# Sums of the rotary parts on GpSimd and second-tile scores by halves of the queries, in a fused attention, feed-forward and expert kernel

## The chip, the cores and the metric

The kernel runs on the eight cores of one Trainium2 chip. Each core takes two of the sixteen sequences (256 tokens, 128 features) and works alone; there is no traffic between cores. The time is the device time of the slowest core in microseconds. TensorE is written PE, VectorE DVE, ScalarE ACT, GpSimd POOL and SyncE SP.

## The reference, cut to what matters

`_L0_ffn_ref` has two layers. Each normalises queries and keys per head, rotates them, attends locally, and runs a gated feed-forward:

```python
x0n = layernorm(x)
for l in range(2):
    q, k, v = heads(shift_token(x) @ wqkv[l])          # 8 heads of 64
    q, k = l2norm(q) * qs[l], l2norm(k) * ks[l]
    q = q * cos * scale + rotate_half(q) * sin * scale
    k = k * cos / scale + rotate_half(k) * sin / scale
    # windows of 64 tokens: a query sees its own window and the one before it,
    # and only keys from query - 64 up to the query itself
    o = softmax(mask(8 * q @ k.T)) @ v
    x = x + o @ wo[l]
    h = layernorm(shift_token(x)) * lg + lb
    a, g = split(h @ w1[l] + b1)
    x = x + (a * gelu(g)) @ w2[l] + b2
```

To this are added a fast-weight branch, and then, on the normalised sum, an attention with three softmaxes (one of them over the 64 largest scores) and a mixture of eight experts with two chosen per token. All are computed in fp32 or in fp32 split into two parts.

## The kernel before

A core holds two sequences, called strands a and b in the order lists, each as two tiles of 128 tokens (t = 0 and t = 1). A sequence owns four PSUM banks, `bank[:, 0..3]`. The work is cut into beats, such as `("qk", l, t)`, `("turn", l, t)` and `("sim", l, t)`; `layer_beats` lists those of a layer, and each engine runs its part of a beat in its own `beat` function. `TURNS` holds one string for each engine. Every letter takes the next beat of a strand: a and b are the two sequences' layers, e, f and g the fast-weight branch, p and q the top-k attention, m and n the experts, w the weight splits. So the strings are an order written out by hand or by a planner, one queue for each engine, and semaphores join them.

The path around the change, for one layer and sequence:

- `qk`: PE projects queries and keys of a tile into two banks. ACT squares them (L506), and for the first tile copies the queries to `bufB` (L509).
- `norm`: DVE sums the squares (L753, L755). For the first tile it then multiplies the unscaled queries by the cosine table into `bufC` (`cos_part`, L642 with `tab_cos`), and POOL by the sine table into `bufA` (`sin_part`, L390). `unit`: DVE does a Newton step on the inverse root (L662 to L664, with `newt`) and scales what is in PSUM into `bufB`. `rot`: cosine and sine parts of the rest.
- `turn` (t = 2u + h): u is the tile, h = 0 queries, h = 1 keys. PE transposes four blocks of `bufC`, then four of `bufA` onto the same PSUM columns (L937), which adds the two parts. ACT copies the bank to `qkT` (L520).
- `sim`: scores of tile t, for four pairs of heads; heads of a pair lie on the two halves of 64 partitions. In the second tile each query needs its own window and the one before, kept in the layout [own of the first half or previous of the second, and the other way]. DVE takes maxima (L785), ACT exponentials (L530, L527).
- `turn_p`, `pv`, `mean`, `turn_o`, `wo`: transposes of the weights (L933), product with v (`vmix` and `v`), division (L799), transposes and output projection. `ln`, `ln_out`, `gate`, `product`, `down` are the feed-forward; POOL makes the low part of its input (L422).

All matrix products have line L930. In between, POOL splits weights into two parts (L394). SP and POOL issue the loads; POOL's three large loads (L397 to L399) come ahead of its first beat.

Of the kernel before, what the change touches and what calls it, by code (L numbers as in the profile page):

```python
# [47 lines left out]
def layer_beats(l):  # L48
# [36 lines left out]
           "m": (0, MIXTURE), "n": (1, MIXTURE), "w": (0, SPLITS)}  # L85

TURNS = {
    "PE": "aaaaabbaaaaeaabaaaaaaaaaaaaaaabbaaaabbbbaaaaaaabbaaaaabbbfafbabbbbaaabbbbbbbabbbbbbbffbbbbaabbbbbaaaaaagaabagabaaababbggaaaaaaabaaaaaaabbabbbbaaabbaaaaabbbabbbbbabbbaaabbbbabbbbbbbbbbababbbbbpbpmmmmmmmbmbmmbbbmmmmbmbmqqmmnnnnnmnnnnnmnnnnmmmnnnnnmnnnnmmppppppppppppnnnnmmmmmnnnnqqqqqqqqqqqqmppppnpqqqqmmnnpqmqnabeemnwwwwwwwwwwwwwwww",
    "DVE": "aabbaaaaaaaabbaaaaaaaeebbaaaaaaaaaaaaaaabbaaaaaaaebbaaaaabbfffaabbbbbabbbbbbbbbbbbbbbaafbbbbbbbaaaaaabbbbbaagggbbaaaaagbaaaaaaabbaaaaaaaabbaaaaaaabbbbaaaabbabbbbbbbbbbbaabaabbbbbbbbabbbbbbbaambbbbmmbppppmmmmmmbbbbbpmmmmpbbnnnqqqpmmmmppnnnnnnpnnnnqqqmmmmnnnnpppqmmmmqnnnnqqnnnnqqqmmmmppppnnnnqqqqnnnnmmmmpppqqqmmmnnnwwwwwwwwwwwwwwww",
    "Activation": "aabaaabeaaaaaabaaabaaaaaaaaaaaaabaaaaaaaaeaaaaabbbbbbaabbfbaaabbbbbbaabbbbbbbabbbbbbbbaabbbbbaabbaaaagaababbaaaaabbaaaaaaaababbaaaaaaaaaaaabbbbbbaabbbabbbbbbaabbbbbbbbaaabbbbbbbaabbbbbmbbppbmmmmbbmmmmmbbbmbmmmbnqqmnnnnnmmmmnnnnnnnnmmmppppppppppnnnnnnnnmnppmmmmnnnnqqqqqqqqqqppmmmmnnnqqqqnpppqqmmmqnnnabefffgggpqmmnnwwwwwwwwwwwwwwww",  # L90
    "Pool": "aaaaaaaaaaaabbbbbbbbwwwbbbbaaaaaaaaaaaaaaaaaaaaaaaaaaaaaaaawwwwaaaaaaaaaaaaabbbbbbbbbbbbbbbbbbbbbbbbbbbbbbbbwwwbbbbbbbbbbbbbaaaaaaaaaaaaaaaaaaaaaaaaaaaaaaaawwwwwwaaaaapbbbbbbbbbbbbbbbbbbbbbbbbbbbbbbbbbbbbbppppppppppppppqqqqqqqqqqqqqqqaabbeeeffffggggpppppqqqqqmmmmmmmmmmmmmmmmmmmmmmmmmmmmmmmmmmmmnnnnnnnnnnnnnnnnnnnnnnnnnnnnnnnnnnnn",
}


# [8 lines left out]
def build(nc, x_d, out_d, w):  # L103
    ctx = ExitStack()
    with ctx:
# [160 lines left out]
        combT_done combT_ready b2_done acc0_ready at_done at_ready wo_done att_added out_ready""".split()  # L266
        g = {n: sem(n) for n in names}

        names = """qk_done qk_sq qc_ready qkn_ready qkr_ready qn_ready u_ready r_ready qkT_done qkT_ready
        v_done v_ready sim_done max_ready p_ready pT_done pT_ready o_done o_ready oT_done oT_ready  # L270
        mlp_product mlp_sum hnT_ready gelu_ready
        hi_ready lo_ready h2_ready
# [15 lines left out]
        def half(l, t, h):  # L288

            return 2 * (TILES * l + t) + h + 1  # L290
# [67 lines left out]
        def _(pool):  # L358
# [26 lines left out]
            def sin_part(l, s, t, part):  # L385
# [15 lines left out]
            def beat(s, name, a, t):  # L401
                j = TILES * s + t
                if name == "split_qkv":
                    pool.wait_ge(loaded["wqkv1"], 16)
                    pool.wait_ge(loaded["wqkv1_hi"], 16)
                    n = slice(INNER * t, INNER * (t + 1))
                    split_weight(wqkv1_hi[:, n], wqkv1_lo[:, n], wqkv1[:, n])
                if name == "split_w1":
                    pool.wait_ge(loaded["w1"], 16)
                    pool.wait_ge(loaded["w1_hi"], 16)  # L410
                    n = slice(HALF * t, HALF * (t + 1))
                    split_weight(w1_hi[:, a, n], w1_lo[:, a, n], w1[:, a, n])
                if name == "split_up":
                    pool.wait_ge(loaded["m_w1"], 16)
                    pool.wait_ge(loaded["m_w1_hi"], 16)
                    split_weight(m_w1_hi[:, a], m_w1_lo[:, a], m_w1[:, a])
                if name == "load_w2":
                    pool.wait_ge(weights_split, N_SPLITS)
                    nc.gpsimd.dma_start(m_w2[:], w["m_w2"]).then_inc(loaded["m_w2"], 16)
                if name == "ln_out":  # L420
                    pool.wait_ge(gs["hnT_ready"][s], a + 1)
                    nc.gpsimd.tensor_tensor(x_lo[:, s, AT:], hnT[:, s], x_hi[:, s, AT:].bitcast(F32), ALU.subtract  # L422
                                            ).then_inc(gs["lo_ready"][s], 1)
                if name == "y":
                    pool.wait_ge(g["yT_ready"], s + 1)
                    link(nc.gpsimd.tensor_copy(x_hi[:, s, AT:], yT[:, s]))
                    nc.gpsimd.tensor_tensor(x_lo[:, s, AT:], yT[:, s], x_hi[:, s, AT:].bitcast(F32), ALU.subtract
                                            ).then_inc(gs["lo_ready"][s], 1)
                if name == "norm" and t == 0:
                    pool.wait_ge(tab_ready, a + 1)  # L430
                    pool.wait_ge(gs["qc_ready"][s], a + 1)

                    pool.wait_ge(gs["qkn_ready"][s], unit(a, t))
                    sin_part(a, s, t, 0).then_inc(gs["r_ready"][s], 1)
                if name == "rot":
                    if t == 1:
                        pool.wait_ge(gs["qn_ready"][s], scaled(a, t, 0))
                        sin_part(a, s, t, 0).then_inc(gs["r_ready"][s], 1)
                    pool.wait_ge(gs["qn_ready"][s], scaled(a, t, 1 if t else 0))
                    sin_part(a, s, t, 1).then_inc(gs["r_ready"][s], 1)  # L440
                if name == "scores":
                    pool.wait_ge(gs["raw_ready"][s], t + 1)
                    pool.nop(nofuse=True)
                    if t == 1:
                        nc.gpsimd.tensor_copy(csc[j][:, 0:P], raw[j][:, 0:P])
                    nc.gpsimd.tensor_tensor(csc[j][:, tok(t)], raw[j][:, tok(t)], causal, ALU.add).then_inc(gs["cm_ready"][s], 1)
                if name == "sparse":

                    j = TILES * s + a
                    pool.wait_ge(gs["top_ready"][s], a + 1)  # L450
                    link(nc.gpsimd.tensor_tensor(wrk[j], wrk[j], raw[j][:, 0:S], ALU.subtract))
                    pool.nop(nofuse=True)
                    link(nc.gpsimd.tensor_scalar(wrk[j], wrk[j], 0.0, None, ALU.is_lt))
                    nc.gpsimd.tensor_tensor(wrk[j], wrk[j], raw[j][:, 0:S], ALU.mult).then_inc(gs["sp_ready"][s], 1)
# [473 lines left out]
        def _(pe):  # L928
# [26 lines left out]
            def beat(s, name, a, t):  # L955
# [72 lines left out]
                if name == "turn":  # L1028
                    u, h = divmod(t, 2)
                    if u == 0:  # L1030
                        pe.wait_ge(gs["v_ready"][s], unit(a, h))
                    pe.wait_ge(gs["u_ready"][s], half(a, u, h))
                    parts = [buf[:, TILES * s + u, HEADS * h:HEADS * (h + 1)].rearrange("p a b -> p (a b)") for buf in (bufC, bufA)]

                    for k, part in enumerate(parts):
                        if k == 1:
                            pe.wait_ge(gs["r_ready"][s], half(a, u, h))
                        for i in range(4):
                            last = turn_onto(bank[:, 2 * u + h, tok(i)], part[:, tok(i)], start=(k == 0 and i == 0), stop=(k == 1 and i == 3))
                    last.then_inc(gs["qkT_done"][s], 1)  # L1040
                if name == "sim":
                    pe.wait_ge(gs["qkT_ready"][s], half(a, t, 1))
# [7 lines left out]
                    for i in range(4):  # L1050
                        c, end = i * P, i == 3
                        q = [qkT[64 * h:64 * h + 64, s, i] for h in range(2)]
                        kk = [qkT[64 * h:64 * h + 64, s, 4 + i] for h in range(2)]
                        if t == 0:
                            for h in range(2):
                                last = mm(o[h][:, c:c + P], q[h][:, 0:P], kk[h][:, 0:P], start=False, stop=end)
                        else:


                            for h in range(2):  # L1060
                                mm(o[h][:, c:c + 64], q[h][:, P:2 * P], kk[h][:, P:P + 64], start=False, stop=False)
                            for h in range(2):
                                mm(o[h][0:64, c + 64:c + P], q[h][:, P:P + 64], kk[h][:, 64:P], start=False, stop=end)
                            for h in range(2):
                                last = mm(o[h][64:128, c + 64:c + P], q[h][:, P + 64:2 * P], kk[h][:, P + 64:2 * P], start=False, stop=end)
                    last.then_inc(gs["sim_done"][s], 1)
                if name == "turn_p":
                    u, h = divmod(t, 2)
# [266 lines left out]
```

## Time and profile before

| what | us |
|---|---|
| median of three runs | 197.56 |
| lowest run | 197.07 |
| the profiled execution, its own time | 198.93 |
| span of its slowest core (5) | 197.1 |
| spans of the eight cores | 193.3 to 197.1 |

The span runs from the first to the last instruction of a core. The profile shows one execution. Starts are microseconds from the span's start. A group's mean is the duration of one instruction; matmuls are pipelined, so their durations overlap, and distances between starts tell more than durations.

### The profile page before, as it was taken

What the parts mean: (1) busy time and instruction counts of PE and PEld (TensorE: products, weight loads), DVE (VectorE), ACT (ScalarE), POOL (GpSimd) and SP (SyncE); (2) the same over time, 40 slices, a digit from 0 to 9 for tenths busy, and PEclk for the clock granted to TensorE, in tenths of its full rate; (3) what the DMA queues carried; (4) which work ended last, traced back from release to release, by engine and by line L of the source; (5) the groups of instructions that cost most, each with busy time, mean ns of one, the idle gap of its engine ahead of it and who ended that gap; (6) DMA issues with size and microseconds to landing.
All of it is one profiled execution on the core that took longest, in us unless ns stands there. A gap on an engine that the chain in (4) does not pass through costs nothing.

```text
span 197.1 us, 4332 instructions; the slowest of 8 cores (193.3 to 197.1 us)
## 1 busy us (share of the span) xinstructions
PE 179.0 (91%) x1576; PEld 151.2 (77%) x1576; DVE 144.6 (73%) x480; ACT 123.8 (63%) x305; POOL 61.0 (31%) x74
## 2 busy tenths in 40 slices
PE   0495979999979999999999989999999999999994
PEld 0242558587858897778777878889999999999993
DVE  2389898687668997489888258597598999965813
ACT  3256746566598677698575596468537556459650
POOL 0267524305450343710540771001030074063000
PEclk9998897999999999999999699999999999999999
DMA  6998992002009202000020007400000000000001
GB/s 134 291 308 276 328 344 85 0 0 57 0 3 319 111 0 56 3 0 3 2 54 5 0 0 239 190 2 3 0 0 3 2 0 3 0 0 7 0 0 53
DMA packets 5396, 14.20 MB, mean 72 GB/s; under 512 B 461, under 2 KB 3327, under 8 KB 4991
## 3 DMA queue, kind: packets, MB, share of 16 engines
q1 hardware_dynamic: 4511, 7.66, 12.7%
q0 software_dynamic: 576, 5.68, 8.8%
q10 hardware_dynamic: 288, 0.59, 1.2%
q8 instruction: 12, 0.20, 0.4%
q14 instruction: 9, 0.07, 0.1%
HBM read 12.60 MB, written 0.26 MB: 65 GB/s over the span
## 4 chain that ended last, share of the span: by engine, by line
PE 72%; DVE 9%; ACT 8%; issue 4%; DMA 4%; POOL 2%; SPq 0%; DVEq 0%; POOLq 0%
PE ps L930 58%; PE ps L933 7%; PE ps L937 7%; DMA x<-x 4%; ACT ge L568 2%; DVE qk_n L753 2%; ACT qkT L520 2%; DVE bufB L642 1%; ACT L570 1%; POOL bufA L390 1%; ACT bufB L530 1%; DVE stats L670 1%; DVE xn L683 1%; DVE bufC L642 1%; DVE newt L662 1%
## 5 line engine op out<-in xcount | busy, mean ns | idle before, releaser
L390 POOL TENSOR_TENSOR bufA<-bufB,tab_sin 128x512 f32<-128x512 f32 x16 | 21.1, 1330 | 46.9 <-DVE bufB L642 28.0
L602 ACT ACTIVATE qkT<-ps,small 128x256 f32<-128x256 f32 x64 | 25.6, 482 | 12.3 <-PE ps L930 12.2
L930 PE MATMUL ps<-m_w,qkT 128*128 128x128 f32 x256 | 31.2, 276 | 0.0
L930 PEld LDWEIGHTS ps<-m_w,qkT 128*128 128x128 f32 x256 | 29.9, 192 | 0.2
L930 PE MATMUL ps<-x_hi,m_w_hi 128*128 128x256 f32 x64 | 19.6, 307 | 0.0
L930 PE MATMUL ps<-x_hi,m_w_lo 128*128 128x256 f32 x64 | 17.9, 280 | 0.0
L930 PE MATMUL ps<-x_lo,m_w_hi 128*128 128x256 f32 x64 | 17.9, 280 | 0.0
L930 PE MATMUL ps<-wqkv,hT 128*128 128x512 f32 x24 | 15.1, 763 | 2.2 <-DMA wqkv<-in_wqkv 1.6
L930 PEld LDWEIGHTS ps<-qkT 64*128 64x128 f32 (+1 forms) x256 | 12.4, 163 | 5.3 <-issue 3.4
L933 PE MATMUL ps<-ident,bufB 128*128 128x128 f32 x104 | 16.1, 289 | 0.2 <-ACT bufB L530 0.2
L930 PE MATMUL ps<-qkT 64*64 64x64 f32 (+2 forms) x256 | 15.7, 273 | 0.0
L642 DVE TENSOR_TENSOR bufB<-ps,ssq 128x256 f32<-128x256 f32 (+1 forms) x28 | 14.7, 537 | 0.8
L933 PEld LDWEIGHTS ps<-ident,bufB 128*128 128x128 f32 x104 | 12.5, 148 | 3.1 <-DVE bufB L642 1.0
L785 DVE TENSOR_REDUCE ssq<-ps 128x4 f32<-128x512 f32 x16 | 10.9, 683 | 4.5 <-PE ps L930 4.4
L520 ACT COPY qkT<-ps 128x512 f32<-128x512 f32 x16 | 9.2, 586 | 6.4 <-PE ps L937 6.4
L539 ACT COPY bufC<-ps 128x512 f32<-128x512 f32 x16 | 8.9, 590 | 6.7 <-PE ps L933 6.7
L647 DVE MATCH_REPLACE8 bufB<-top,bufB 128x256 f32<-128x256 f32 x32 | 12.9, 409 | 0.2 <-issue 0.2
L930 PEld LDWEIGHTS ps<-x_hi,m_w_hi 128*128 128x128 f32 x64 | 12.1, 189 | 0.3
L930 PEld LDWEIGHTS ps<-x_hi,m_w_lo 128*128 128x128 f32 x64 | 12.1, 189 | 0.1
L930 PEld LDWEIGHTS ps<-x_lo,m_w_hi 128*128 128x128 f32 x64 | 12.1, 188 | 0.0
L647 DVE MAX8 top<-bufB 128x8 f32<-128x256 f32 x32 | 11.9, 413 | 0.0
L530 ACT ACTIVATE bufB<-ps,ssq,q_factor 128x128 f32<-128x128 f32 x32 | 11.8, 466 | 0.0
(201 smaller groups left out, 429.5 us busy)
## 6 DMA issues: line engine op xcount, KB each, us to landing
m_w_hi<-in_m_w POOLq DMA_DIRECT2D x1, 2048.0 KB, 17.2
m_w<-in_m_w SPq DMA_DIRECT2D x1, 2048.0 KB, 9.1
m_w<-in_m_w POOLq DMA_DIRECT2D x1, 2048.0 KB, 11.2
vmix<-v SPq DMA_DIRECT2D x8, 130.0 KB, 2.4
m_w<-in_wqkv SPq DMA_DIRECT2D x1, 768.0 KB, 21.4
wqkv_hi<-in_wqkv POOLq DMA_DIRECT2D x1, 768.0 KB, 11.1
m_w<-in_w SPq DMA_DIRECT2D x1, 684.0 KB, 12.6
w_hi<-in_w POOLq DMA_DIRECT2D x1, 684.0 KB, 9.3
```

The source lines that it names most:

```text
L390: return nc.gpsimd.tensor_tensor(bufA[:, j, hs].rearrange("p h (a n) -> p h a n", a=2), halves[:, :, ::-1], tab, ALU.mult)
L520: nc.scalar.copy(qkT[:, s, 4 * h:4 * h + 4, tok(i)], bank[:, 2 * i + h, :].rearrange("p (b n) -> p b n", n=P)).then_inc(gs["qkT_ready"][s], 1)
L530: last = nc.scalar.activation(bufB[:, j, rows].rearrange("p a b -> p (a b)")[:, k * P:(k + 1) * P], bank[:, 2 * i + h, P * k:P * k + P], A ...
L539: nc.scalar.copy(bufC[:, TILES * s + i, HEADS * h:HEADS * (h + 1)].rearrange("p h n -> p (h n)"), bank[:, 2 * i + h, :]).then_inc(gs["pT_r ...
L568: nc.scalar.activation(ge[0:n, s, c, :], src, ACT.Gelu, bias=b1g[0:n, a, c:c + 1]).then_inc(gs["gelu_ready"][s], 1)
L602: last = nc.scalar.activation(hbuf[:, s, a % 2, 2 * t + i, :], bank[:, 1 - t, S * i:S * (i + 1)], ACT.Relu, bias=m_b1[:, a, 2 * t + i:2 * ...
L642: return nc.vector.tensor_tensor(out, a, b, op)
L647: return op(*args, **kw)
L785: link(nc.vector.tensor_reduce(ssq[:, j, cols], sim, AX_X, ALU.max))
L930: return nc.tensor.matmul(out, a, b, start=start, stop=stop, skip_group_check=shared)
L933: return nc.tensor.transpose(out, a, ident[:])
L937: return nc.tensor.matmul(out, a, ident[:], start=start, stop=stop, is_transpose=True, skip_group_check=shared)
```

## The change

Three things are changed. POOL, behind the sine part of the first tile's queries, waits for DVE's cosine part and adds the two into `bufA`; `turn` with t = 0 then waits for this sum and transposes only the four blocks of `bufA`. A new semaphore, `qsum_ready`, carries it, and the count in `r_ready` is adapted. The scores of the second tile are computed by halves of the queries: each half of 64 queries takes all of its 128 keys in one product, for the first half with its two key windows exchanged in order. And the four strings of `TURNS` have a new order of the same beats; of each the start is shown.

```diff
-    "PE": "aaaaabbaaaaeaabaaaaaaaaaaaaaaabbaaaabbbbaaaaaaabbaaaaabbbfafbabbbbaaabb...
-    "DVE": "aabbaaaaaaaabbaaaaaaaeebbaaaaaaaaaaaaaaabbaaaaaaaebbaaaaabbfffaabbbbb...
-    "Activation": "aabaaabeaaaaaabaaabaaaaaaaaaaaaabaaaaaaaaeaaaaabbbbbbaabbfbaaa...
-    "Pool": "aaaaaaaaaaaabbbbbbbbwwwbbbbaaaaaaaaaaaaaaaaaaaaaaaaaaaaaaawwwwaaaaaaa...
+    "PE": "aaabbaabaaaaaaaaeaaaaaaaaabbbbbbaaaaaaaaaaaaaabbafaaaaabbbabfabbbabaaff...
+    "DVE": "aabbaaaaaaaabbaaeeaaaaabbaaaaaaaaaaaaaaaeaaaaaaabbbbaaaaabbfffaabbbba...
+    "Activation": "aabaabaaaaaaaaababeaaaaaeaaaaaaaaaaaaaaaabaaaaabbbbbbaabbbfaaa...
+    "Pool": "aaaaaaaaaaaabbbbbbbbwwwbbbbaaaaaaaaaaaaaaaaaaaaaaaaaaaaaaawwwwaaaaaaa...
...
+            def add_queries(j):
+
+                return nc.gpsimd.tensor_tensor(bufA[:, j, 0:HEADS], bufA[:, j, 0:HEADS], bufC[:, j, 0:HEADS], ALU.add)
...
                     pool.wait_ge(gs["qkn_ready"][s], unit(a, t))
-                    sin_part(a, s, t, 0).then_inc(gs["r_ready"][s], 1)
+                    link(sin_part(a, s, t, 0))
+                    pool.wait_ge(gs["u_ready"][s], half(a, t, 0))
+                    add_queries(j).then_inc(gs["qsum_ready"][s], 1)
...
-                    pe.wait_ge(gs["u_ready"][s], half(a, u, h))
-                    parts = [buf[...] for buf in (bufC, bufA)]
+                    if t == 0:
+                        pe.wait_ge(gs["qsum_ready"][s], a + 1)
+                    else:
+                        pe.wait_ge(gs["u_ready"][s], half(a, u, h))
+                    parts = [buf[...] for buf in ((bufA,) if t == 0 else (bufC, bufA))]
 
                     for k, part in enumerate(parts):
                         if k == 1:
-                            pe.wait_ge(gs["r_ready"][s], half(a, u, h))
+                            pe.wait_ge(gs["r_ready"][s], scaled(a, u, h if u else 0))
...
                             for h in range(2):
-                                mm(o[h][:, c:c + 64], q[h][:, P:2 * P], kk[h][:, P:P + 64], start=False, stop=False)
+                                mm(o[h][0:64, c:c + P], q[h][:, P:P + 64], kk[h][:, 64:P + 64].rearrange("p (b n) -> p b n", n=64)[:, ::-1],
+                                   start=False, stop=end)
                             for h in range(2):
-                                mm(o[h][0:64, c + 64:c + P], q[h][:, P:P + 64], kk[h][:, 64:P], start=False, stop=end)
-                            for h in range(2):
-                                last = mm(o[h][64:128, c + 64:c + P], q[h][:, P + 64:2 * P], kk[h][:, P + 64:2 * P], start=False, stop=end)
+                                last = mm(o[h][64:128, c:c + P], q[h][:, P + 64:2 * P], kk[h][:, P:2 * P], start=False, stop=end)
```

The parts of the new order that the prediction speaks of, as sequences of beats (strand, name, layer and t). PE before: `a sim 01, a turn_p 00, a turn_p 01, b qk 01`; after: `a sim 01, b qk 01, b v 00, a turn_p 00, a turn_p 01`. PE before: `b sim 01, b turn_p 00, b turn_p 01, a qk 10`; after: `a qk 10, b sim 01, b turn_p 00`; and likewise `b qk 10` ahead of `a sim 11`. PE at the start before: `a qk 00, a qk 01, b turn_x`; after: `a qk 00, b turn_x, a qk 01`. DVE before: `a norm 10, f down, b mean 02, b mean 03, a unit 10`; after: `a norm 10, b max 02, b max 03, b mean 00, b mean 01, a unit 10`, and `b norm 10, a max 12, a max 13, a mean 10, a mean 11, b unit 10`; and `e fw_norm` stands ahead of `a max 00`. ACT before: `b exp 10, a ln_out 10`; after: `a ln_out 10, b exp 10`.

## Rows read from the trace of the kernel before

**Rows 1.** The page: busy time by engine, and the granted clock in 40 slices.

```profile
PE 179.0 (91%) x1576; PEld 151.2 (77%) x1576; DVE 144.6 (73%) x480; ACT 123.8 (63%) x305; POOL 61.0 (31%) x74
...
PEclk9998897999999999999999699999999999999999
```

**Rows 2.** The list of cores: span and mean granted clock of two of them.

```profile
core 5: 197.1 us, clock 0.974
core 6: 194.1 us, clock 1.000
```

**Rows 3.** Stretches: length, busy time (count) by engine, clock, DMA share, GB/s.

```profile
56.43:74.16 17.73, 17.56 (x197) 14.59 (x195) 15.93 (x41) 13.75 (x32) 4.54 (x4) 1.00 0.33 120
82.86:102.15 19.29, 19.25 (x209) 16.14 (x208) 17.30 (x43) 15.18 (x33) 5.29 (x5) 1.00 0.04 10
...
160.00:170.00 10.00, 10.00 (x90) 10.00 (x89) 9.74 (x39) 5.09 (x16) 4.46 (x8) 1.00 0.01 2
```

**Rows 4.** Timeline of PE, scores and turns: start, length, engine, line, count.

```profile
58.10 2.64 PE L930 MATMUL ps<-qkT 64*128 64x64 f32 x48
60.68 1.09 PE L933 MATMUL ps<-ident,bufB 128*128 128x128 f32 x8
...
77.16 1.16 PE L930 MATMUL ps<-qkT 64*128 64x128 f32 x16
78.25 0.44 PE L937 MATMUL ps<-ident,xn 128*128 128x128 f32 x2
...
82.42 0.60 PE L937 MATMUL ps<-ident,bufC 128*128 128x128 f32 x4
82.85 0.60 PE L937 MATMUL ps<-ident,bufA 128*128 128x128 f32 x4
```

**Rows 5.** Timeline of PE, products with v on the two column halves.

```profile
40.34 0.22 PE L930 MATMUL ps<-vmix,bufC 128*64 128x65 f32 x1
40.35 0.22 PE L930 MATMUL ps<-v,bufC 128*64 128x65 f32 x1
40.40 0.22 PE L930 MATMUL ps<-vmix,bufC 128*64 128x65 f32 x1
```

**Rows 6.** Timeline of POOL's sine parts, and one turn of PE.

```profile
15.74 1.30 POOL L390 TENSOR_TENSOR bufA<-bufB,tab_sin 128x512 f32<-128x512 f32 x1
...
24.36 1.55 POOL L390 TENSOR_TENSOR bufA<-bufB,tab_sin 128x512 f32<-128x512 f32 x1 [0.35 <-DVE qk_n L755]
...
66.59 1.57 POOL L390 TENSOR_TENSOR bufA<-bufB,tab_sin 128x512 f32<-128x512 f32 x1 [9.44 <-DVE qk_n L755]
69.75 1.27 POOL L390 TENSOR_TENSOR bufA<-bufB,tab_sin 128x512 f32<-128x512 f32 x1 [1.60 <-DVE bufB L642]
73.34 0.60 PE L937 MATMUL ps<-ident,bufC 128*128 128x128 f32 x4
```

**Rows 7.** Timeline of DVE: Newton steps, cosine parts, and items after waits.

```profile
15.93 1.15 DVE L642 TENSOR_TENSOR newt<-newt,qk_n 128x16 f32<-128x16 f32 x1
...
20.31 0.17 DVE L642 TENSOR_TENSOR newt<-newt,qk_n 128x16 f32<-128x16 f32 x1
...
24.10 2.36 DVE L642 TENSOR_TENSOR bufC<-bufB,tab_cos 128x512 f32<-128x512 f32 x2
...
59.29 0.48 DVE L825 TENSOR_SCALAR xT<-ps,small 128x256 f32<-128x256 f32 x1 [0.67 <-ACT x_hi L573]
...
77.37 1.28 DVE L642 TENSOR_TENSOR bufC<-bufB,tab_cos 128x512 f32<-128x512 f32 x2
...
88.93 0.69 DVE L785 TENSOR_REDUCE ssq<-ps 128x4 f32<-128x512 f32 x1 [0.70 <-PE ps L930]
...
110.70 0.69 DVE L785 TENSOR_REDUCE ssq<-ps 128x4 f32<-128x512 f32 x1 [3.05 <-PE ps L930]
```

**Rows 8.** Chain that ended last, cores 5 and 6, scores and gate: start, length.

```profile
107.38 5.50 PE ps L930 x59
...
105.30 4.48 PE ps L930 x59
```

More of the change, by code:

```diff
@@ L87 @@
 TURNS = {
-    "PE": "aaaaabbaaaaeaabaaaaaaaaaaaaaaabbaaaabbbbaaaaaaabbaaaaabbbfafbabbbbaaabbbbbbbabbbbbbbffbbbbaabbbbbaaaaaagaabagabaaababbggaaaaaaabaaaaaaabbabbbbaaabbaaaaabbbabbbbbabbbaaabbbbabbbbbbbbbbababbbbbpbpmmmmmmmbmbmmbbbmmmmbmbmqqmmnnnnnmnnnnnmnnnnmmmnnnnnmnnnnmmppppppppppppnnnnmmmmmnnnnqqqqqqqqqqqqmppppnpqqqqmmnnpqmqnabeemnwwwwwwwwwwwwwwww",
-    "DVE": "aabbaaaaaaaabbaaaaaaaeebbaaaaaaaaaaaaaaabbaaaaaaaebbaaaaabbfffaabbbbbabbbbbbbbbbbbbbbaafbbbbbbbaaaaaabbbbbaagggbbaaaaagbaaaaaaabbaaaaaaaabbaaaaaaabbbbaaaabbabbbbbbbbbbbaabaabbbbbbbbabbbbbbbaambbbbmmbppppmmmmmmbbbbbpmmmmpbbnnnqqqpmmmmppnnnnnnpnnnnqqqmmmmnnnnpppqmmmmqnnnnqqnnnnqqqmmmmppppnnnnqqqqnnnnmmmmpppqqqmmmnnnwwwwwwwwwwwwwwww",
@@ L90 @@
-    "Activation": "aabaaabeaaaaaabaaabaaaaaaaaaaaaabaaaaaaaaeaaaaabbbbbbaabbfbaaabbbbbbaabbbbbbbabbbbbbbbaabbbbbaabbaaaagaababbaaaaabbaaaaaaaababbaaaaaaaaaaaabbbbbbaabbbabbbbbbaabbbbbbbbaaabbbbbbbaabbbbbmbbppbmmmmbbmmmmmbbbmbmmmbnqqmnnnnnmmmmnnnnnnnnmmmppppppppppnnnnnnnnmnppmmmmnnnnqqqqqqqqqqppmmmmnnnqqqqnpppqqmmmqnnnabefffgggpqmmnnwwwwwwwwwwwwwwww",
-    "Pool": "aaaaaaaaaaaabbbbbbbbwwwbbbbaaaaaaaaaaaaaaaaaaaaaaaaaaaaaaaawwwwaaaaaaaaaaaaabbbbbbbbbbbbbbbbbbbbbbbbbbbbbbbbwwwbbbbbbbbbbbbbaaaaaaaaaaaaaaaaaaaaaaaaaaaaaaaawwwwwwaaaaapbbbbbbbbbbbbbbbbbbbbbbbbbbbbbbbbbbbbbppppppppppppppqqqqqqqqqqqqqqqaabbeeeffffggggpppppqqqqqmmmmmmmmmmmmmmmmmmmmmmmmmmmmmmmmmmmmnnnnnnnnnnnnnnnnnnnnnnnnnnnnnnnnnnnn",
+    "PE": "aaabbaabaaaaaaaaeaaaaaaaaabbbbbbaaaaaaaaaaaaaabbafaaaaabbbabfabbbabaaffabbbbbbbaabbbbbbbbbbbaaaaaagbbbbbaabagabaaababbggbaaaaaaabbaaaaaaaaaaabbbbbbaaaaabbbabbbbbabbbaaabbbbabbbbbbbbbbababbbbpbpmmbmmmmmbmbmmbbbmmmmbmbmmmqqmnnnnmnnnnnnnmmnmnnnmnnnppppppppppppnmmmnnnmmmnnnnnmmqqqqqqqqqqqqppppnnnmmnqqqqnpnnpqmqnabeemnwwwwwwwwwwwwwwww",
@@ new lines @@
+    "DVE": "aabbaaaaaaaabbaaeeaaaaabbaaaaaaaaaaaaaaaeaaaaaaabbbbaaaaabbfffaabbbbafbaabbbbbbbbbbbbbbbaabbbbbbbaaaabbbbbaagggaaaabbabgbbaaaaaaaaaaaaaaabbaaaaaaabbbbaaaabbabbbbbbbbbbbaabaabbbbbbbbabbbbbbbaammmbbbbbpppppmmmmbbmmbbbmmmmppbbnpmmmmpnnqqqqnnnnnnmmmmpqqnnnnpppqqnnnnqmmmmqnnnnmmmmqqqppppnnnnqqqqnnnnnnnnmmmmpppqqqmmmnnnwwwwwwwwwwwwwwww",
+    "Activation": "aabaabaaaaaaaaababeaaaaaeaaaaaaaaaaaaaaaabaaaaabbbbbbaabbbfaaabbbbbaababbbbbbbabbbbbbbbaaabbbbbaaaabbgaababbaaaaabbabaaaaaaabaaaaaaaabaaaaabbbbbbaabbbabbbbbababbbbbbbbaaabbbbbbbaabbbbbmpbbpmbmmmbbmmmmmbbbmbmmmbmqnqmmmnnnnnnnnnnmmmmmppppppppppnnnnnnnnppppmmmnnnmmmmqqqqqqqqqqnnnnnqqqqnnnnppqqmpmmmnnnqabefffgggpqmmnnwwwwwwwwwwwwwwww",
@@ L92 @@
+    "Pool": "aaaaaaaaaaaabbbbbbbbwwwbbbbaaaaaaaaaaaaaaaaaaaaaaaaaaaaaaaawwwwaaaaaaaaaaaaabbbbbbbbbbbbbbbbbbbbbbbbbbbbbbbbwbbbbbbbbbwbbbbaaaaaaaaaaaaaaaaaaaaaaaaaaaaaaaawwwwwwwaaaaabbbbbbbbbbbbbbbbbbbbbbbbbbbbbbbbbbbbbpqqppppppppppppppqqqqqqqqqqqqqaabbeeeffffggggpppppqqqqqmmmmmmmmmmmmmmmmmmmmmmmmmmmmmmmmmmmmnnnnnnnnnnnnnnnnnnnnnnnnnnnnnnnnnnnn",
 }
@@ L267, in build @@
         g = {n: sem(n) for n in names}
-        names = """qk_done qk_sq qc_ready qkn_ready qkr_ready qn_ready u_ready r_ready qkT_done qkT_ready
+        names = """qk_done qk_sq qc_ready qkn_ready qkr_ready qn_ready u_ready r_ready qsum_ready qkT_done qkT_ready
         v_done v_ready sim_done max_ready p_ready pT_done pT_ready o_done o_ready oT_done oT_ready
@@ L1031, in beat @@
                         pe.wait_ge(gs["v_ready"][s], unit(a, h))
-                    pe.wait_ge(gs["u_ready"][s], half(a, u, h))
-                    parts = [buf[:, TILES * s + u, HEADS * h:HEADS * (h + 1)].rearrange("p a b -> p (a b)") for buf in (bufC, bufA)]
+                    if t == 0:
+                        pe.wait_ge(gs["qsum_ready"][s], a + 1)
+                    else:
+                        pe.wait_ge(gs["u_ready"][s], half(a, u, h))
+                    parts = [buf[:, TILES * s + u, HEADS * h:HEADS * (h + 1)].rearrange("p a b -> p (a b)") for buf in ((bufA,) if t == 0 else (bufC, bufA))]
                     for k, part in enumerate(parts):
                         if k == 1:
-                            pe.wait_ge(gs["r_ready"][s], half(a, u, h))
+                            pe.wait_ge(gs["r_ready"][s], scaled(a, u, h if u else 0))
                         for i in range(4):
-                            last = turn_onto(bank[:, 2 * u + h, tok(i)], part[:, tok(i)], start=(k == 0 and i == 0), stop=(k == 1 and i == 3))
+                            last = turn_onto(bank[:, 2 * u + h, tok(i)], part[:, tok(i)], start=(k == 0 and i == 0),
+                                             stop=(k == len(parts) - 1 and i == 3))
                     last.then_inc(gs["qkT_done"][s], 1)
```

## The prediction

> **What bounds the kernel now.** I first read the page of the profile for the busy shares: TensorE (PE) is busy 179.0 of 197.1 us, VectorE (DVE) 144.6, ScalarE 123.8, GpSimd (POOL) 61.0 [rows 1]. Next the list of cores: core 5 is the slowest with 197.1 us at a mean clock of 0.974, core 6 needs 194.1 us at 1.000 [rows 2], so part of what the metric sees is clock, not work. Then the table of stretches: from 160 to 170 us PE is busy 10.00 of 10.00 us, so the expert tail has no gap; in 56.43 to 74.16 and 82.86 to 102.15, where layer 1's queries and keys of one sequence and the attention of the other run, PE is at 99% but DVE at 90% too (15.93 of 17.73, 17.30 of 19.29) [rows 3]. The reader is to see that PE is the bound nearly everywhere after the start, and that a second engine stands right behind it in two stretches of 37 us together. What shortens PE ahead of the tail reaches the end, unless DVE keeps the old pace.
>
> **Scores of the second tile.** The step ("sim", t = 1) now issues, per pair of heads, two products of 64x128 weights and 64 moving columns, then four of 64x64 weights and 64 columns. An fp32 product stands in the trace as two records: 4 x 6 x 2 = 48. They start at 58.10 and the next step at 60.68: 2.58 us. The first tile's scores, 16 records of 64x128 weights and 128 columns, all of one kind, take from 77.16 to 78.25: 1.09 us [rows 4]. In moving columns the two are equal: 16 records in pairs make 8 x 128 = 1024; 48 records, 16 in pairs and 32 in fours, make (8 + 8) x 64 = 1024. The difference, 1.49 us, I put to the eight changes of shape (two for each head pair), 0.19 us each.
>
> After the change there are only 64x64 weights and 128 columns: 4 x 4 x 2 = 32 records, in fours again 1024 columns, with no change of shape inside the step. If fours run side by side as pairs do in the first tile, the step costs 1.09 us. No row shows fours of 128 columns. Nearest for two column halves are the products with v: two records with different moving data start at 40.34 and 40.35, the next pair at 40.40 [rows 5], 0.06 us for 65 columns of both. So column halves overlap there, and row halves in the first tile's scores. The other bound is that the two column halves of one row half follow each other: 2 x 1.09 less a shared run-out, say 2.0 us. The gain per step is between 0.6 and 1.49 us; I take 1.49, as both kinds of overlap have a row. Four such steps: 5.96 us (bounds 2.4 and 5.96). The moving operand with its two halves exchanged has no row on PE; nothing is the lower bound, since the columns are the same, and the last rival prices the upper one.
>
> The Trainium skill has a rule on this, in TensorEngine Tiling, Key Properties: changing the tiling mode drains TensorE, changing only the tile doesn't. By it the step costs what the first tile's scores do; the trace agrees as far as [rows 4] show both.
>
> **First turn of each layer.** Turn 0 issues four transposes from bufC and four from bufA. Four take from 82.42 to 82.85, 0.43 us [rows 4]. Those from bufC go in four places (two sequences, two layers): 1.7 us. PE saves 5.96 + 1.7 = 7.7 us.
>
> **GpSimd's sum.** One 128x512 fp32 operation is added four times. POOL's sine part, of the same size, takes 1.27 us, and up to 1.57 beside DVE; so 1.3 to 1.6 each, 5.2 to 6.4 us of POOL. It runs behind the sine part, waits for that to land and for DVE's cosine part, released by the same signal and shorter. In layer 1 of the first sequence the sine part runs 66.59 to 68.16; the sum would end near 69.6, the next item of POOL's queue comes at 69.75, and the turn at 73.34 [rows 6]: 3.7 us of cover, nothing behind it moves. At the start the sine part runs 15.74 to 17.04, so the sum ends near 18.4 and the next sine part slips 0.3 us, for a turn over 3 us later. The cover is the projections and v; without it a turn would wait 1.3 us. The two new waits on PE replace others.
>
> The sum's real price is on DVE. A Newton step of 128x16 took from 15.93 to 17.08, 1.15 us, ending with POOL's sine part (15.74 to 17.04); the same step took 0.17 at 20.31. And two cosine parts took 2.36 us where POOL's began at 24.36, against 1.28 at 77.37 with POOL idle [rows 6, 7]. So an operation of DVE that meets the sum can lose 0 to 1.3 us. In layer 0, sequence a, Newton follows the norm at once: a coin's toss, 0.4. In sequence b three cosine parts follow: 0.9. In layer 1 the new order puts two "max" and two "mean" items, which read PSUM, between norm and Newton: some 3.9 us (four times 0.69 and two times 0.6), in which sine part and sum (2.9) end: 0. Together 1.3 (bounds 0 and 5.2).
>
> The skill's page SBUF — State Buffer, in SBUF: two separate sides, speaks against the change here: a GpSimd operation and a DVE operation with two SBUF inputs exclude each other for the whole instruction. Rows 6 and 7 agree in kind. By that rule each place is all or nothing, up to 5.2 us.
>
> **New order.** The beats are the same. Layer 1's first projection now stands ahead of the second tile's scores of the other sequence, and ScalarE releases the feed-forward's normalised input ahead of four exponentials near 107 us. At the start PE waits for sequence b's transpose ahead of a's second projection, while ScalarE came to that projection's squares late anyway; I count it zero, between a gain and a loss of 1 us. POOL's loads are issued where they were; two weight splits and a few expert beats trade places in the covered part.
>
> **From PE's 7.7 us to the end.** Up to 50 us: a scores step and two turns, 1.49 + 0.43 + 0.43; DVE's exponentials' maxima come later behind the fast-weight norm, but PE has projection and v to do meanwhile; I keep all 2.35 less the 1.3 of the port, 1.1. From 50 to 80: DVE follows at once, with 0.67 us of idle time before its item at 59.29; 1.9 saved, 0.6 kept. From 80 to 103: DVE waited 0.70 us at 88.93 for these scores, and the projection put ahead feeds it sooner; 1.9 saved, 1.1 kept. From 103 to 118 DVE waits 3.05 us at 110.70 for the scores [rows 7]; the 1.5 is kept. Late in each stretch it is DVE that is late next. The gapless tail passes it on. Sum: 1.1 + 0.6 + 1.1 + 1.5 = **4.3 us**. The profiled execution took 198.93 us (span 197.1), 1.4 over the median of 197.56: by its measure 194.6, against the median 193.3.
>
> **Rivals.**
> 1. PE sets the whole time, and the new order turns DVE's items round it: all 7.7 us, 189.9. For it: PE at 99% in both DVE stretches. Against: DVE at 90%, and the port.
> 2. Column halves follow each other: PE saves 2.4 + 1.7 = 4.1, of which the same share, 4.3 of 7.7, arrives: 2.3 us, 195.3. The skill's TensorE: Matmul & The Clock Gate, Part 3, says that weight loads overlap running products only where row groups differ, and the four share two row groups. Against: rows 5.
> 3. More slow clock. The same 59 records took 5.50 us on core 5 and 4.48 on core 6 [rows 8], and core 5's granted clock dips in that slice, as it does near 18 and 32 us [rows 1]. A dip costs about 1 us. With less PE work and the same DVE chain the gaps grow; two more dips on the slowest core, or as much of the port: 2 us back, 195.3.
> 4. Slower than before: the exchanged halves, or the change of tile, break the stream. At 0.19 us a break, sixteen instead of eight and 1.09 us of columns make 4.1 us a step, 1.5 more than now; four steps cost 6.0, the turns give 1.7 back: up to 4.3 slower, of which 2 to 4 arrive: 200.6. It decides from a step of 3.0 us (2.58 + 1.7 / 4). Against: in the first tile's scores, alternating row halves break nothing.
>
> **Numbers.** Forecast 193.3 (own range 191.3 to 194.7), chance 0.50; rival 1 0.15; rival 2 0.13; rival 3 0.15; rival 4 0.07. Range 189.9 to 196.6: from rival 1 through 2 and 3 with a dip more; it leaves out rival 4 and the outer edges. About 2% can be told from no change: 193.6 and 201.5. Faster: 0.33 of the forecast's 0.50, rival 1's 0.15, 0.06 of rivals 2 and 3: 0.54. Slower by over 2%: 0.02. Within: 0.44.
>
> **What would show it.** The second tile's scores: 32 records in 1.1 us from first to next step (right), 2.0 (rival 2), 3.0 or more (rival 4). Turn 0: four transposes in 0.43 us with no wait for POOL. POOL busy near 66 us, PE near 171. DVE's idle time in the two stretches almost gone, PE with gaps there instead. Wrong would be a step of 1.1 us with a span shorter by 7 (PE alone counts), or by under 3 with more dips, or Newton and cosine parts over 1 us in layer 1.

## The result, and the profile after

The changed kernel takes 196.96 us against 198.37 for the kernel before in the same comparison (the median of 197.56 ahead of the prediction rested on three runs): ratio 0.9946, 95% interval 0.9922 to 0.9971. That is about 1.1 us faster, where 4.3 us were forecast, and outside the stated range. Executions in the slower state, most of them with a whole die at a clock of 0.82 to 0.90, are left out everywhere. TensorE's work fell as costed; the time did not follow.

The page of the profile after, with the busy times:

```profile
span 195.0 us, 4180 instructions; the slowest of 8 cores (193.8 to 195.0 us)
PE 169.2 (87%) x1496; PEld 141.4 (73%) x1496; DVE 148.0 (76%) x480; ACT 124.0 (64%) x305; POOL 66.5 (34%) x78
```

Against [rows 1], PE lost 9.8 us of busy time, of which the slow clock of the core shown before is a part; POOL gained 5.5 for the four sums, and DVE 3.4 though it runs the same 480 instructions. That last number is the one to stop at. The list of cores, read with [rows 2], says where the measured 1.1 us come from:

```profile
core 2: 195.0 us, clock 1.000
core 6: 194.4 us, clock 0.999
```

Core 6 needed 194.1 us at clock 1.000 before [rows 2] and needs 194.4 now. At equal clock this profile shows no gain at all. The eight cores' median span did go from 195.5 to 194.5, but the slower clocks before, 0.974 on the slowest core, have no counterpart now. The other executions agree. Cores with a mean clock of 0.998 or more needed 194.4 us with the change and 194.3 before; but before, 131 of 352 core spans show a mean clock below 0.995, and with the change 2 of 88. The metric takes the slowest core, so by the spans all of the 1.1 us comes from fewer stretches at a lower granted clock (the dips of the prediction), and none of it is less time at full clock.

A measure that leaves out both the clock and the arrival of the inputs is used below: on the cores of a trace with a clock of 0.998 or more, the time from the start of GpSimd's first sine part to the last output projection on PE, as a median. I call it the clean length. It is 173.4 us before (three cores) and 173.8 with the change (eight cores). Its values on the cores of one trace mostly agree within 0.1 us; a step that meets or misses another at the start moves single ones by up to 1 us.

All traces below are read on cores with a clock of 0.999 or 1.000 where nothing else is said. The two edits on PE in the trace after, core 6 (start, length, shape, count, idle time before):

```profile
30.56 0.60 PE L936 MATMUL ps<-bandb,identb 128*128 128x512 bf16 x2 [0.68 <-ACT qkT L526]
31.09 1.10 PE L936 MATMUL ps<-qkT 64*64 64x128 f32 x32
32.13 2.84 PE L936 MATMUL ps<-wqkv,hT 128*128 128x512 f32 x6
...
44.46 0.60 PE L943 MATMUL ps<-ident,bufA 128*128 128x128 f32 x4
44.90 0.60 PE L943 MATMUL ps<-ident,bufC 128*128 128x128 f32 x4
...
59.71 1.10 PE L936 MATMUL ps<-qkT 64*64 64x128 f32 x32
60.75 0.66 PE L939 MATMUL ps<-ident,bufB 128*128 128x128 f32 x4
62.16 0.66 PE L939 MATMUL ps<-ident,bufB 128*128 128x128 f32 x4 [0.76 <-ACT bufB L536]
```

The 32 records of the second tile's scores take from 31.09 to 32.13, 1.04 us, and 1.04 again at 59.71; they took 2.58 [rows 4]. The first turn takes 0.44 us from bufA alone. But PE now stands idle behind ScalarE's exponentials (L536), ahead of the second transposes at 62.16. The stretch from 57 to 74 us on core 6, before and after (length, then busy time of PE, PEld, DVE, ACT, POOL, clock, DMA share, GB/s):

```profile
57.00:74.00 17.00, 17.00 (x192) 14.81 (x192) 14.58 (x39) 12.19 (x30) 5.35 (x4) 1.00 0.34 126
...
57.00:74.00 17.00, 15.63 (x176) 12.72 (x176) 15.32 (x40) 12.71 (x31) 6.09 (x5) 1.00 0.41 141
```

PE had no gap there, and now has 1.4 us of gaps. What DVE and POOL did at the start, core 6 after:

```profile
14.63 2.04 DVE L668 SCALAR_TENSOR_TENSOR newt<-ssq 128x16 f32<-128x16 f32 x1
16.70 0.17 DVE L648 TENSOR_TENSOR newt<-newt,qk_n 128x16 f32<-128x16 f32 x1
16.91 1.13 DVE L670 SCALAR_TENSOR_TENSOR ssq<-newt,ssq 128x16 f32<-128x16 f32 x1
...
24.70 4.03 DVE L648 TENSOR_TENSOR bufC<-bufB,tab_cos 128x512 f32<-128x512 f32 x3
```

```profile
15.32 1.30 POOL L390 TENSOR_TENSOR bufA<-bufB,tab_sin 128x512 f32<-128x512 f32 x1
16.70 1.30 POOL L394 TENSOR_TENSOR bufA<-bufA,bufC 128x512 f32<-128x512 f32 x1
...
24.95 1.55 POOL L390 TENSOR_TENSOR bufA<-bufB,tab_sin 128x512 f32<-128x512 f32 x1 [0.20 <-DVE qk_n L761]
26.59 1.60 POOL L394 TENSOR_TENSOR bufA<-bufA,bufC 128x512 f32<-128x512 f32 x1
```

Newton's last step, 0.17 us of work, starts at 16.91 and ends at 18.04, with POOL's sum (16.70 to 18.00). Three cosine parts take 4.03 us: one of them meets the sine part, one the sum, and each of these two is held until GpSimd is through and takes 1.75 us instead of 0.68, on all eight cores.

### The profile page after: what moved, and what is told of

Read it like the earlier page. It is cut to its first block, busy times and chain, and to the rows that moved or that the text cites. A ratio compares the mean times of both kernels' runs of the same rounds, so it can differ in the third digit from the quotient of the medians.

```text
span 195.0 us, 4180 instructions; the slowest of 8 cores (193.8 to 195.0 us)
## 1 busy us (share of the span) xinstructions
PE 169.2 (87%) x1496; PEld 141.4 (73%) x1496; DVE 148.0 (76%) x480; ACT 124.0 (64%) x305; POOL 66.5 (34%) x78
## 4 chain that ended last, share of the span: by engine, by line
PE 56%; DVE 18%; ACT 12%; issue 5%; DMA 4%; POOL 2%; SPq 0%; DVEq 0%; ACTq 0%; POOLq 0%
PE ps L936 47%; PE ps L939 5%; DMA x<-x 4%; PE ps L943 4%; DVE qk_n L759 3%; ACT bufB L536 3%; DVE bufB L648 3%; DVE bufC L648 2%; ACT bufA L512 1%; DVE newt L668 1%; POOL bufA L390 1%; ACT ge L574 1%; ACT qkT L526 1%; DVE ssq L670 1%; DVE stats L676 1%
## 5 line engine op out<-in xcount | busy, mean ns | idle before, releaser
L939 PE MATMUL ps<-ident,bufB 128*128 128x128 f32 x104 | 15.1, 279 | 2.0 <-ACT bufB L536 1.7
L936 PE MATMUL ps<-wqkv,hT 128*128 128x512 f32 x24 | 13.4, 688 | 3.1 <-DMA wqkv<-in_wqkv 2.0
L939 PEld LDWEIGHTS ps<-ident,bufB 128*128 128x128 f32 x104 | 11.5, 142 | 4.6 <-ACT bufB L536 2.4
L648 DVE TENSOR_TENSOR bufC<-bufB,tab_cos 128x512 f32<-128x512 f32 x16 | 12.8, 823 | 0.0
L885 DVE SCALAR_TENSOR_TENSOR fast<-ps,comb,fast 128x128 f32<-128x128 f32 x32 | 9.5, 342 | 3.9 <-PE ps L936 3.9
L536 ACT ACTIVATE bufB<-ps,ssq,q_factor 128x128 f32<-128x128 f32 x32 | 11.9, 467 | 0.2 <-DVE ssq L796 0.2
```

Of the source, the lines that this page charges most:

```text
L536: last = nc.scalar.activation(bufB[:, j, rows].rearrange("p a b -> p (a b)")[:, k * P:(k + 1) * P], bank[:, 2 * i + h, P * k:P * k + P], A ...
L648: return nc.vector.tensor_tensor(out, a, b, op)
L885: last = nc.vector.scalar_tensor_tensor(y_out[:, u], bank[:, EXPERT_OUT, tok(i)], comb[:, u, a:a + 1], y_out[:, u], ALU.mult, ALU.add)
L936: return nc.tensor.matmul(out, a, b, start=start, stop=stop, skip_group_check=shared)
L939: return nc.tensor.transpose(out, a, ident[:])
```

## The experiments

After the result three theories stood. **A, the port:** the sums on GpSimd keep DVE from its operations with two SBUF inputs. **B, the chain:** PE is busy, but DVE and ScalarE set the time, so that PE's savings never counted. **C, the order:** the new order costs what the edits give. Ratios are to the kernel before on the same chip; a step of one kernel against another is a difference of ratios times 198.4 us, and is better supported by the clean lengths.

### The four that split the change

The change is undone in parts. The scores alone, with all the rest of the kernel before:

```diff
  # e1_scores: before.py, and in "sim", t = 1
+ mm(o[h][0:64, c:c + P], q[h][:, P:P + 64], kk[h][:, 64:P + 64] with its halves exchanged, ...)
+ mm(o[h][64:128, c:c + P], q[h][:, P + 64:2 * P], kk[h][:, P:2 * P], ...)
```

> The old order and the old turn; only the second tile's scores are by halves of the queries. Theory A (the sums on GpSimd block VectorE in layer 0, two places, 2.0 us): the scores' own gain is real, each step 1.04 us instead of 2.58, and some 2 to 3 us of the 6.2 arrive: ratio to before 0.985 to 0.990. Theory B (TensorE is busy but a chain through VectorE and ScalarE sets the time, whatever the sums do): 0.5 us at most, ratio 0.997 to 1.000. Theory C (the new order costs what the edits give): the old order keeps 4 us or more, ratio 0.980 or less.

Measured: 194.63 us, ratio 0.9811 (0.9777 to 0.9845). One edit alone is three times better than the whole change. Theory B falls: of the 6.2 us saved on PE, 3.7 arrive. The clean length is 170.8 us, 2.6 less than before; the rest of the 3.7 is clock again (4 of 48 core spans below 0.995). The timeline of this kernel's DVE, core 0, is the clean start:

```profile
16.63 0.18 DVE L642 TENSOR_TENSOR newt<-newt,qk_n 128x16 f32<-128x16 f32 x1
16.84 0.18 DVE L664 SCALAR_TENSOR_TENSOR ssq<-newt,ssq 128x16 f32<-128x16 f32 x1
...
23.67 2.96 DVE L642 TENSOR_TENSOR bufC<-bufB,tab_cos 128x512 f32<-128x512 f32 x3
```

Against 1.13 and 4.03 after: the two collisions cost DVE 0.95 and 1.07 us, 2.02 together.

```diff
  # e2_sum: before.py, and the sum on POOL with the halved turn 0; old scores, old order
+ link(sin_part(a, s, t, 0)); pool.wait_ge(gs["u_ready"][s], half(a, t, 0))
+ add_queries(j).then_inc(gs["qsum_ready"][s], 1)
```

> The old order and the old scores; only the sum on GpSimd and the halved first turn. Theory A: in layer 0 a Newton step and three cosine parts lose 2.0 us together, the turns give 1.7 us of TensorE back: 0 to 1 us slower, ratio 1.000 to 1.005; in layer 1, where Newton follows the norm's sum more closely than in the new order, a Newton step of over 1 us shows. Theories B and C: the sum is hidden, ratio 0.995 to 1.000.

Measured: 201.06 us, 1.0132 (1.0088 to 1.0176): 2.6 us slower, more than any theory said; the clean length is 176.2, 2.8 more. The Newton steps of layer 1 are the reason that was foreseen and not counted. Both take 1.14 to 1.19 us on all eight cores; they are shown with the kernel that has both edits in the old order, below.

```diff
  # e3_order: before.py with the four new TURNS strings
```

> Only the new order, with the old turn and the old scores. Theory A: the order suits the short scores step but costs little: 0 to 1 us slower, ratio 1.000 to 1.005. Theory C: 2 us slower or more, 1.010 or more, with the loss in the first 45 us, where the fast weights' norm stands ahead of the first maxima. Theory B: about 1.000.

Measured: 200.28 us, 1.0111 (1.0071 to 1.0152): 2.2 us slower, theory C; the clean length is 176.3, 2.9 more. Half of that lies in the place that it named: from GpSimd's first sine part, sequence a's layer norm in layer 0 is reached after 31.0 us against 29.6 before. The rest comes later, 0.7 us up to b's second scores of layer 1 and 0.8 behind them.

```diff
  # e4_no_sum: after.py without add_queries; turn 0 takes bufC and bufA again
- add_queries(j).then_inc(gs["qsum_ready"][s], 1)
```

> The new order and the new scores, with the old turn (no sum on GpSimd). Theory A: 2 us better than the changed kernel (which has ratio 0.9946), 0.984 to 0.987, and the scores of the first tile of sequence a start 1 us sooner. Theory B and theory C: as the changed kernel, 0.993 to 0.996.

Measured: 196.46 us, 0.9918 (0.9884 to 0.9951). Between the theories: the order takes 1.8 us even where the scores are short (194.63 to 196.46; 2.1 by the ratios, and 1.9 by the clean lengths, 172.7 against 170.8), so it does not pay for itself with them. The sum with its halved turns takes another 0.6 by the ratios and 1.0 by the clean lengths (173.8 against 172.7).

### The old order with both edits, and the order in thirds

```diff
  # e5_old_order: after.py with the four old TURNS strings
```

> Both edits of the code, the old order. If the costs add (scores alone 0.9811, sum alone 1.0132 to before), this gives 0.994, and no Newton step or cosine part is slower than with the sum alone. If the port's cost is hidden once TensorE has less to do, 0.983 to 0.988.

Measured: 197.26 us, 0.9977 (0.9948 to 1.0007): the costs add, and a little more. The clean length, 173.8, is that of the changed kernel. Layer 1 of this kernel, core 2, POOL and then DVE:

```profile
66.22 1.29 POOL L394 TENSOR_TENSOR bufA<-bufA,bufC 128x512 f32<-128x512 f32 x1
...
93.23 1.31 POOL L394 TENSOR_TENSOR bufA<-bufA,bufC 128x512 f32<-128x512 f32 x1
```

```profile
66.35 1.20 DVE L668 SCALAR_TENSOR_TENSOR newt<-ssq 128x16 f32<-128x16 f32 x1
...
93.43 1.14 DVE L670 SCALAR_TENSOR_TENSOR ssq<-newt,ssq 128x16 f32<-128x16 f32 x1
```

Two more steps of 0.17 us ended only with POOL's sum (67.55 against 67.51, and 94.57 against 94.54). In the old order all four sums collide, in the new one only those of layer 0 (in layer 1, on all eight cores of the one trace and on none of the other). The sum with its halved turns costs 3.0 us of clean length in the old order and 1.0 in the new. So for the sum the new order is worth 2 us, which is what it costs otherwise.

The next three take the new scores without the sum, and the new strings in one stretch each.

```diff
  # e6_start, e7_middle, e8_tail: e1_scores with TURNS[e] = old[:i] + new[i:k] + old[k:]
  # cuts: PE 65 and 150, DVE 68 and 150, Activation 67 and 150, Pool 100 and 160
```

> The new scores, no sum; the new order only up to the first scores of sequence b in layer 0, the old order from there. The order costs 1.0107 (0.9918 by 0.9811) as a whole. Theory A (the start costs it, since sequence b's transpose and the fast weights' norm come first): 0.990, all of it here. Theory C, as the two traces place it (the projection put ahead of the other sequence's scores costs 2 to 3 us, half of which comes back; the start 1 us or less): 0.981 to 0.985.

Measured: 194.64 us, 0.9843 (0.9806 to 0.9881), against 194.63 for the old order: nothing by the medians, 0.6 us by the ratios and by the clean lengths (171.4 against 170.8). The medians hide it, as none of this kernel's 48 core spans has a clock below 0.995.

> The new scores, no sum; the new order only from sequence b's second-tile scores in layer 0 to the products with v of sequence a in layer 1. Theory C: most of the order's cost is here, 0.985 to 0.988, with the output projection of b in layer 0 2 us later than with the old order. Theory A: 0.981, nothing here.

Measured: 195.23 us, 0.9870 (0.9832 to 0.9908).

> The new scores, no sum; the new order only from the middle of layer 1 on, experts and top-k included. In the traces some 0.8 us of the order's cost arises between the projection of the last layer and the experts' first outputs, where two products of the experts stand ahead of sequence b's layer norm: 0.984 to 0.986. If TensorE has no gap there and only the order of the same products differs, 0.981.

Measured: 194.82 us, 0.9855 (0.9815 to 0.9894). These three ratios overlap, so I read the stages. A table of lengths between starts on PE, each from one core's trace:

| stage, us | old order | start new | middle new | tail new | all new |
|---|---|---|---|---|---|
| GpSimd's first sine part to a's first scores | 7.99 | 8.81 | 8.00 | 7.99 | 8.80 |
| a's first scores to b's first, layer 0 | 22.40 | 21.48 | 22.42 | 22.42 | 21.47 |
| a's first scores to a's layer norm, layer 0 | 20.81 | 20.64 | 20.83 | 20.83 | 20.63 |
| a's layer norm, layer 0, to b's second scores, layer 1 | 59.12 | 59.08 | 60.01 | 59.19 | 59.96 |
| from there to the last output projection | 82.83 | 82.85 | 82.88 | 83.42 | 83.37 |

(The second line overlaps the third and is not added to the others. In it the new start gains 0.9 us, as b's first scores stand ahead of other work there.) The start costs 0.8 us ahead of the first scores and gives 0.2 back up to a's layer norm. The middle costs 0.9 us and the tail 0.5 to 0.6, in the hybrid and in the whole. By the clean lengths of all cores the three hybrids cost 0.6, 0.9 and 0.5 us, 2.0 together, and the whole order 1.9: the costs add.

### The port and the turn, each by itself

```diff
  # e9_load: e4_no_sum, and behind the sine part, to a buffer nobody reads
+ pool.wait_ge(gs["u_ready"][s], half(a, t, 0))
+ nc.gpsimd.tensor_tensor(scratch[:], bufB[:, j, 0:HEADS], bufC[:, j, 0:HEADS], ALU.add)
```

> New order, new scores, old turn, and GpSimd still does four additions of the same size right behind the sine parts, but of bufB and bufC into a buffer that nobody reads; TensorE waits for it only ahead of the first tile's scores. Port theory: its load alone costs what the sum costs. In layer 0 a Newton step over 1 us and three cosine parts in 4.0 us, sequence a's second scores 2 us later than without additions, 1.5 us at the end: ratio 0.996 to 1.001 (0.9918 without additions). Wait theory (TensorE's turn waits for the sum, DVE's loss is covered): as without additions, 0.991 to 0.993.

Measured: 198.53 us, 1.0011 (0.9993 to 1.0029). PE waits for these additions only ahead of the first tile's scores, a wait that the cut above leaves out and that is over long before (in the trace ScalarE's `qkT` releases sequence a's first scores, 7 us behind the addition), and in no turn; yet they cost 1.8 us over 0.9918, and 2.0 of clean length (174.7). Core 1, DVE and then POOL:

```profile
15.91 1.20 DVE L647 TENSOR_TENSOR newt<-newt,qk_n 128x16 f32<-128x16 f32 x1
17.14 1.13 DVE L669 SCALAR_TENSOR_TENSOR ssq<-newt,ssq 128x16 f32<-128x16 f32 x1
...
25.23 4.04 DVE L647 TENSOR_TENSOR bufC<-bufB,tab_cos 128x512 f32<-128x512 f32 x3
```

```profile
16.98 1.25 POOL L439 TENSOR_TENSOR scratch<-bufB,bufC 128x512 f32<-128x512 f32 x1
...
27.01 1.71 POOL L439 TENSOR_TENSOR scratch<-bufB,bufC 128x512 f32<-128x512 f32 x1
```

The same two signs, 1.13 and 4.04. On the other seven cores the first Newton step takes the whole loss at once, 2.70 to 3.25 us, and ends with the addition, as here on core 4, DVE and then POOL:

```profile
15.00 2.98 DVE L667 SCALAR_TENSOR_TENSOR newt<-ssq 128x16 f32<-128x16 f32 x1
...
16.65 1.28 POOL L439 TENSOR_TENSOR scratch<-bufB,bufC 128x512 f32<-128x512 f32 x1
```

So theory A is shown: GpSimd's operation alone costs the time. That PE waits for the sum is not the cause.

```diff
  # e10_no_add: after.py; turn 0 takes bufA as the sine part leaves it, the cosine part is left out
- add_queries(j).then_inc(gs["qsum_ready"][s], 1)
+ sin_part(a, s, t, 0).then_inc(gs["qsum_ready"][s], 1)
```

> New order, new scores, and the first turn takes only bufA, to which nothing is added: the cosine parts of the first tile's queries are left out of the scores. It shows what four transposes less in four places are worth when GpSimd does nothing for them. If TensorE's time counts: 1.7 us less than 0.9918, 0.984. By the traces, where only sequence b's turn in layer 1 moved what follows: 0.3 to 0.9 us, 0.987 to 0.990.

Measured: 195.54 us, 0.9871 (0.9842 to 0.9900). In the stages, from a's second scores of layer 0 to b's of layer 1, 75.14 us against 75.61 without halved turns, and ahead of them another 0.3 are gained: of the 1.7 us of transposes, 0.8 arrive (172.0 against 172.7; 0.9 by the ratios). The changed kernel differs from this one by the additions alone, and is 1.8 us longer (173.8).

```diff
  # e11_layer1: after.py with the sum and the halved turn for a = 1 only
+ if a == 0: sin_part(a, s, t, 0).then_inc(gs["qsum_ready"][s], 1)
```

> The changed kernel with the sum in layer 1 only; in layer 0 the first turn takes both buffers again. Port theory: the 2.0 us of layer 0 go, and in layer 1 no operation of DVE with two inputs from SBUF meets the sum in this order, so that the halved turns' 0.4 us stay: 0.3 to 0.6 us better than without any sum, ratio 0.989 to 0.991, and 1.5 to 2 us better in the spans than the changed kernel. If the sum costs in itself, between these two: 0.993.

Measured: 195.94 us, 0.9881 (0.9861 to 0.9901). The range covers the expected value; against the changed kernel 1.3 us better, against no sum 0.7 by the ratios and 0.4 by the same stage (75.19 us).

```diff
  # e12_half: e1_scores with new order only from PE 110, DVE 105, Activation 108 on, up to 150
```

> New scores, no sum, old order but for the stretch from layer 1's first feed-forward products of sequence b to the products with v of sequence a in layer 1, where b's projection stands ahead of a's second-tile scores. The kernel with the whole middle in the new order lost nothing up to sequence a's first scores of layer 1 and 0.8 us from there to b's: if that placing is right, this one costs the same 0.6 to 0.9 us over the old order (0.9811 on its chip), 0.984 to 0.987; if the loss came from the projection of a ahead of b's scores in layer 0, nothing, 0.981.

Measured: 195.68 us, 0.9847 (0.9822 to 0.9872), and the stage that holds the middle takes 59.92 us, all of the middle's 60.01. So the loss comes where sequence b's projection of layer 1 stands ahead of a's second scores. The chain of waits shows how. This kernel, core 2 (start, length, what):

```profile
83.03 1.42 PE ps L930 x5
84.44 0.02 issue
84.46 1.09 ACT bufA L506 x2
85.55 0.48 ACT bufB L509
86.03 1.41 ACT bufB L530 x4
87.44 0.04 issue
87.49 0.66 PE ps L933 x4
```

and the old order with the same scores, core 0:

```profile
81.80 0.40 ACT x_hi L573
82.20 2.77 ACT bufB L530 x8
84.97 0.04 issue
85.02 0.66 PE ps L933 x4
```

In the old order eight exponentials (L530) run without a break and release the second transposes at 85.02. In the new one ScalarE does four, waits 0.68 us for the projection, squares and copies it (1.57 us), and only then does the second four: 87.49. Counted from sequence a's first scores on each core, the second transposes come 2.3 us later, of which 1.5 are won back by b's second scores. No run moves ScalarE's work alone: where the loss arises is shown by this run, the chain behind it is read from the traces. The tail's 0.6 us I haven't taken apart: two expert products stand ahead of b's last layer norm there, which starts 1.1 us later behind b's second scores, but that this is the cause is argued only.

## Why the prediction was wrong, by its own steps

- **Scores of the second tile: right on PE, too much kept.** 1.04 us for 32 records, against 1.09 forecast; fours of 64x64 with 128 columns run side by side, the exchanged halves cost nothing. Rivals 2 and 4 fall. The Trainium skill's TensorEngine Tiling, Key Properties, holds here in both halves: no drain between tiles of one mode, and eight changes of mode were worth 2.58 less 1.04, 0.19 us each. Three pairs of kernels differ only in the scores (before and scores alone, new order without and with them, sum without and with them); 3.7, 3.8 and 3.1 us arrive by the ratios, 2.6, 3.6 and 2.4 by the clean lengths. The stages of the prediction kept 4.3 for the scores. Against the 2.6: 0.4 and 0.9 arrived in the two middle stages, as forecast (0.5 and 0.9), but 0.8 and 0.6 in the first and the last, where 1.5 was kept each time. What takes up the rest there stays open.
- **First turn: right on PE, a third too much kept.** 0.44 us each, 1.7 in all; 0.8 arrive, where the stages kept 1.2.
- **GpSimd's sum on DVE: the mechanism was right, the size off.** The term was 1.3 us (0.4 for the coin's toss, 0.9 for the cosine parts, 0 in layer 1). It measured 0.95, 1.07 and 0: 2.0, of which 1.8 arrive. The toss was loaded: the sum follows the sine part by 0.08 us, and Newton's last step met it on six of eight cores in the changed kernel and on 15 of 16 in the two with the old order. The rule of the Trainium skill's SBUF — State Buffer, SBUF: two separate sides, was to be taken at its word, all or nothing for each operation. The trace agrees: 0.17 against 1.13, and 0.68 against 1.75, with nothing in between for these steps. Both collisions arrive. From the sine part to a's first scores it is 9.32 us with the sum and 8.36 where only the addition is missing; from the start of a's first scores to that of b's second scores, which holds the second collision, it is 34.54 us with the sum against 33.61 with neither the sum nor the halved turns.
- **The new order: counted at nothing, and even credited.** This step failed most. It cost 1.9 us of clean length with the short scores and 2.9 with the old. The prediction kept 1.1 us in the third stage because "the projection put ahead feeds it sooner"; it feeds DVE's norm sooner, and it puts 1.57 us of ScalarE's work, and a wait for it, ahead of the exponentials that the other sequence's path runs through. What is queued behind a moved step was followed on DVE and PE, not on ScalarE. Of the start, which was counted zero between a gain and a loss of 1 us, 0.6 us is a loss; what causes that part is open.
- **The sum of it.** In clean length: scores 2.6 and turns 0.8 gained, the additions 1.8 and the order 1.9 lost. That is 0.3 us slower, and 0.4 is measured (173.4 to 173.8). The forecast had 4.3 and 1.2 gained, 1.3 and 0 lost.
- **Clock.** Rival 3 had gaps grow and dips with them, the rest of the forecast kept. The gaps grew, PE is busy 15.63 of 17.00 us from 57 to 74; the dips became fewer, from 131 of 352 core spans to 2 of 88. In the profile before, four cores have a lower clock near 32 us and take 28.2 us from a's second scores of layer 0 to b's, against 26.7 on the others; three have one near 110 us and take 84.4 us for the last stage of the table, against 83.4. With the change no core has a lower clock in either place. That they went is the 1.1 us that the metric shows, and no step of the prediction has it. Why they went is not shown: they are fewer with the scores alone (4 of 48) and with the order alone (7 of 48), and more with the sum alone (25 of 40).

The best kernel of this study is the scores alone, 0.9811, which beats both; with the new start it is as fast by its median (194.64).

## What to carry to other kernels

Count an operation of GpSimd not only by the time it takes on its own queue but by every DVE operation with two SBUF inputs that can start inside it; a step of 0.17 us pays the whole rest of it. When a step is moved ahead, follow its outputs to each engine that evicts them, and ask what there is now behind them; the engine that is two thirds busy can be the one on the path. And split a change of three parts before judging it: here one part was worth 3.7 us, and the other two took most of it back. When the cores of a kernel differ in granted clock, compare cores at equal clock too: the median of the slowest core showed a gain here that the work does not have.

## What the runs showed of the hardware

Not expected was how sharp the exclusion between GpSimd and DVE is: in five places shown above a DVE step ended within 0.05 us of GpSimd's end, while reductions and evictions from PSUM beside GpSimd's sine parts of the same size kept their 0.64 to 0.69 us. Steps with a single SBUF input are not always free of it: in the trace of the scores alone, DVE's clamp of 128x16 took 0.80 us, up to 23.76, beside sine parts that ended at 23.73, and 0.17 elsewhere:

```profile
19.03 0.17 DVE L755 TENSOR_SCALAR qk_n<-qk_n 128x16 f32<-128x16 f32 x1
...
22.96 0.80 DVE L755 TENSOR_SCALAR qk_n<-qk_n 128x16 f32<-128x16 f32 x1
```

So the sine parts that stood in the kernel before already cost DVE 1.0 us at the three cosine parts (2.96 against some 1.9), which no experiment here has tried to win back.
